# Attention with turned scores: row maxima turned alone and added in PSUM, value product in column tiles, inverse by exp(-ln)

### What is the reference?

```python
def _attn(q, k, v):
    s = jnp.einsum('bhqd,bhkd->bhqk', q, k) * SCALE
    p = jax.nn.softmax(s, axis=-1)
    return jnp.einsum('bhqk,bhkd->bhqd', p, v)
# q = _ln(x @ Wq + bq), k = _ln(y_main @ Wk + bk), k_dca = _ln(y_dca @ Wkv_dca[k]), per head
ctx = _attn(qT, k.transpose(0, 2, 1, 3), v.transpose(0, 2, 1, 3))
ctx_dca = _attn(qT, k_dca.transpose(0, 2, 1, 3), v_dca.transpose(0, 2, 1, 3))
ctx = ctx + DCA_WEIGHT * ctx_dca      # after both go back to (b, s1, 256)
return ctx @ Wo + bo
...
x = x + jnp.tanh(g_xattn[1]) * _L1_xattn_ref(_layernorm(x), ctx_1024, ...)
```

### Which lines change?

- The scores are made twice: once as before (tokens x keys), now only for the maxima, and once turned (keys x tokens), in 128-column matmuls that leave their accumulation open.
- The negated maxima of a group are turned by one transpose, copied out by ScalarE, and added to the turned scores in PSUM by 8 matmuls with four rows each (`ind` against `mT`). ScalarE takes one exponential over 512 columns for each of two banks.
- The exponentials lie as keys x tokens, so they are not turned or copied. The value product has the values as the stationary side, 32 columns wide, each head in a column tile of its own (`ps[32 * j:32 * j + 32, ...]`), and once more with `ones` for the denominators.
- The inverse of the denominators is Exp(-Ln) on ScalarE, and one VectorE multiplication for each group gives the turned context. The output projection takes 4 blocks of `wo`, whose rows the host repeats for the two softmaxes.
- `keep_up` before the query transposes goes from 6 to 9 matmuls, the one after the first scores from 4 to 2. A load `ind` is new, `wo` is twice as long.

```diff
-W_0, W_DT, W_F, W_Q, W_S, W_T, W_M = 4, 2, 5, 6, 0, 4, 6
...
+W_0, W_DT, W_F, W_Q, W_S, W_T, W_M = 4, 2, 5, 9, 0, 2, 6
...
-        wo = sb("wo", [P, K2, D])
+        wo = sb("wo", [P, HGS, D])
...
-        vst_all = sb("vst", [P, (T2 * H + SIDE - 1) * VW])
-        vst = vst_all[:, 0:T2 * H * VW].rearrange("p (t h c) -> p t h c", t=T2, h=H)
+        vst = sb("vst", [P, T2, H, VW])
+        ones = sb("ones", [P, T2, 2, HD])
         kk = sb("kk", [P, T2, H, HD])
...
         sm = diag[:, :, :, :].rearrange("p t n c -> p (t n c)")
-        prob = sm[:, 0:2 * HG * L].rearrange("p (i b a k) -> p i b a k", i=2, b=2, a=2)
-        probT = sm[:, 2 * HG * L:4 * HG * L].rearrange("p (i b a t q) -> p i b a t q", i=2, b=2, a=2, t=T2)
-        rec = sb("rec", [P, H, 2])
-        opr = ksq[:, :, :, :].rearrange("p t h c -> p (t h c)").rearrange("p (h w c) -> p h w c", h=H, w=2)
-        ctok = sb("ctok", [P, H, HD])
-        cT = sb("cT", [P, K2, P])
+        prob = sm.rearrange("p (g b a t q) -> p g b a t q", g=HGS, b=2, a=2, t=T2)
+        rec = sb("rec", [P, 2, 2, P])
+        oT = ksq[:, :, :, :].rearrange("p t h c -> p (t h c)").rearrange("p (g q) -> p g q", g=HGS)
         bT = xT
         rt = sb("rt", [P, 6, E])
         rk = sb("rk", [P, 2, E, E])
         rs = sb("rs", [P, 1])
         mth = sb("mth", [P, NG, INTER])
         ma = sb("ma", [P, 2, INTER])
+        ind_in = mth[:, :, :].rearrange("p a c -> p (a c)")[0:64 + HG, 0:4 * P].rearrange("p (a t c) -> p a t c", a=2, t=T2)
         hg = csb[:, :, :].rearrange("p n l -> p (n l)")[:, 0:MM * P]
...
-        TPB = (4, 5)
-        CTB, WOB = (0, 1), 5
-        PV = (2, 3)
+        MTB = 4
+        STB = (2, 3)
+        PV = (5, 0, 1, 5)
+        WOB = 4
+        FILL = 7
         GB = (2, 3, 4, 5, 1)
 
...
+                g.memset(ones[:, 0, 1, :], 0.0).then_inc(sem["pool_const"], 1)
+                g.memset(ones[:, 0, 0, :], 1.0).then_inc(sem["pool_const"], 1)
                 loaded(g, "start")
-
-                g.memset(vst[:, 0, :, HD:HD + 1], 1.0).then_inc(sem["pool_const"], 1)
                 for i in range(2):
-                    mask = vec[:, V_MM + i:V_MM + i + 1].rearrange("p (a c) -> p a c", a=1).to_broadcast([P, H, 1])
-                    c = i * (HD + 1) + HD
-                    g.tensor_copy(vst[:, 1, :, c:c + 1], mask).then_inc(sem["pool_const"], 1)
+                    mask = vec[:, V_MM + i:V_MM + i + 1].to_broadcast([P, HD])
+                    g.tensor_copy(ones[:, 1, i, :], mask).then_inc(sem["pool_const"], 1)
+                g.memset(mx[:, :, :], 0.0).then_inc(sem["zeros"], 1)
+                yield T["conv"]
                 yield T["conv"]
                 g.wait_ge(sem["pool_const"], 1)
                 g.wait_ge(sem["zvar"], 1)
...
                 a.activation(qT[:, 0:HP // 2, :], ps[:, 4, :].rearrange("p (j c) -> p j c", j=HP // 2), ACT.Copy).then_inc(sem["qT"], 1)
-                def exponentials(g):
-                    for b in range(2):
-
-                        a.wait_ge(sem["mx"], 4 * g + 2 * b + 2)
-                        a.wait_ge(sem["less"], 2 * g + b + 1)
-                        for i in range(2):
-
-                            h = HG * g + 2 * i + b
-                            a.activation(prob[:, g % 2, b, i, 0:MAIN], ps[:, SPAIR[g % 2][b], i * L:i * L + MAIN], ACT.Exp, bias=mx[:, h, 0:1]).then_inc(sem["prob"], 1)
-
-                        a.activation(prob[:, g % 2, b, :, MAIN:L], prob[:, g % 2, b, :, MAIN:L], ACT.Exp).then_inc(sem["prob"], 1)
-
-                def turned(g):
+                def exponentials(g, b):
+                    a.wait_ge(sem["sT_ps"], 2 * g + b + 1)
+                    a.activation(prob[:, g, b].rearrange("p a t q -> p (a t q)"), ps[:, STB[b], :], ACT.Exp).then_inc(sem["prob"], 1)
+
+                def reciprocals(g):
                     if g >= 2:
-                        a.wait_ge(sem["pv"], g - 1)
-                    for b in range(2):
-                        if (g, b) not in TURN_V:
-                            a.wait_ge(sem["pT_ps"], 2 * g + 1 + b)
-                            a.activation(probT[:, g % 2, b].rearrange("p a t q -> p (a t q)"), ps[:, TPB[b], :], ACT.Copy).then_inc(sem["pT"], 1)
+                        a.wait_ge(sem["oT"], g - 1)
+                    a.wait_ge(sem["pv"], g + 1)
+                    a.activation(rec[:, g % 2, 0, :], ps[:, PV[g], P:2 * P], ACT.Ln).then_inc(sem["den"], 1)
+                    a.wait_ge(sem["den"], g + 1)
+                    a.activation(rec[:, g % 2, 1, :], rec[:, g % 2, 0, :], ACT.Exp, scale=-1.0).then_inc(sem["rec"], 1)
                 for g in range(HGS):
                     yield T["attn"] + 16 + 4 * g
-                    exponentials(g)
-                    if g < 2:
-                        turned(g)
-                for g in range(2, HGS):
-                    turned(g)
+                    a.wait_ge(sem["mT_ps"], g + 1)
+                    if g >= 2:
+                        a.wait_ge(sem["sT_ps"], 2 * g - 2)
+                    a.activation(mT[:, g % 2, :], ps[:, MTB, 0:P], ACT.Copy).then_inc(sem["mT"], 1)
+                    exponentials(g, 0)
+                    if g >= 2:
+                        reciprocals(g - 2)
+                    exponentials(g, 1)
+                reciprocals(HGS - 2)
+                reciprocals(HGS - 1)
                 yield T["attn"] + 32
                 table(SET_TANH)
-                for k in range(K2):
-                    a.wait_ge(sem["cT_ps"], k + 1)
-                    a.activation(cT[:, k, :], ps[:, CTB[k], 0:P], ACT.Copy).then_inc(sem["cT"], 1)
 
                 yield T["moe"] + 2
...
+                a.activation(ind[:, :, :, :], ind_in, ACT.Copy).then_inc(sem["act_const"], 1)
                 yield T["scan"] + T["d"] * 10
                 scale(qwb.rearrange("p a c -> p (a c)"), qwb.rearrange("p a c -> p (a c)"), HD ** -0.5)
...
-                    if g < HGS:
-
-                        v.wait_ge(sem["s_ps"], g + 1)
-                        b0 = SPAIR[g % 2][0]
-                        sc = ps[:, b0:b0 + 2, :].rearrange("p b (a c) -> p b a c", a=2)
-                        mh = mx[:, HG * g:HG * g + HG, :].rearrange("p (a b) w -> p b a w", b=2)
-                        for b in range(2):
-                            for w, (k0, k1) in ((1, (MAIN, L)), (0, (0, MAIN))):
-                                v.tensor_reduce(mh[:, b, :, w], sc[:, b, :, k0:k1], AX_X, ALU.max, negate=True).then_inc(sem["mx"], 1)
-                            if g >= 2:
-                                v.wait_ge(sem["pT_ps"], 2 * (g - 2) + b + 1)
-                            v.wait_ge(sem["mx"], 4 * g + 2 * b + 1)
-                            v.tensor_tensor(prob[:, g % 2, b, :, MAIN:L], sc[:, b, :, MAIN:L], mh[:, b, :, 1:2].to_broadcast([P, 2, L - MAIN]), ALU.add).then_inc(sem["less"], 1)
-                    if g >= HGS:
-
-                        i = g - HGS
-                        s = slice(HG * i, HG * i + HG)
-                        v.wait_ge(sem["pv"], i + 1)
-                        o = ps[:, PV[i % 2], 0:HG * SIDE * VW].rearrange("p (h x) -> p h x", h=HG)[:, :, 0:VW].rearrange("p h (w c) -> p h w c", w=2)
-                        v.reciprocal(rec[:, s, :], o[:, :, :, HD]).then_inc(sem["o_step"], 1)
-                        v.wait_ge(sem["o_step"], 2 * i + 1)
-                        r = rec[:, s, :].rearrange("p h (w c) -> p h w c", c=1).to_broadcast([P, HG, 2, HD])
-                        v.tensor_tensor(opr[:, s], o[:, :, :, 0:HD], r, ALU.mult).then_inc(sem["o_step"], 1)
-                        v.wait_ge(sem["o_step"], 2 * i + 2)
-                        v.tensor_tensor(ctok[:, s, :], opr[:, s, 0], opr[:, s, 1], ALU.add).then_inc(sem["ctok"], 1)
+                def normalised(g):
+                    v.wait_ge(sem["rec"], g + 1)
+                    v.tensor_tensor(oT[:, g, :], ps[:, PV[g], 0:P], rec[:, g % 2, 1, :], ALU.mult).then_inc(sem["oT"], 1)
+                v.wait_ge(sem["zeros"], 4)
+                for g in range(HGS):
+                    yield T["attn"] + 14 + 2.5 * g
+                    v.wait_ge(sem["s_ps"], g + 1)
+                    b0 = SPAIR[g % 2][0]
+                    sc = ps[:, b0:b0 + 2, :].rearrange("p b (a c) -> p b a c", a=2)
+                    most = mx[:, g, :].rearrange("p (b x) -> p b x", b=2)
+                    for w, (k0, k1) in enumerate(((0, MAIN), (MAIN, L))):
+                        v.tensor_reduce(most[:, :, 2 * w:2 * w + 2], sc[:, :, :, k0:k1], AX_X, ALU.max, negate=True).then_inc(sem["mx"], 1)
+                for g in range(HGS):
+                    yield T["attn"] + 24 + 2.5 * g
+                    normalised(g)
                 yield T["attn"] + 36
                 v.wait_ge(sem["wo_ps"], 1)
...
-                for i, c in ((0, 0), (1, HD + 1)):
+                for i, c in ((0, 0), (1, HD)):
```

(227 more changed lines are left out.)

### What does the profiler show before the change?

How to read it: one execution, slowest core, us unless ns; L and a number is a source line. 1 busy time by engine, 2 the same in 40 slices (tenths; PEclk the granted TensorE clock), 3 DMA queues, 4 the chain that set the end, 5 groups by cost and what they waited for, 6 DMA issues and landing times.

```text
span 127.1 us, 1730 instructions; the slowest of 8 cores (124.7 to 127.1 us)
## 1 busy us (share of the span) xinstructions
PE 104.7 (82%) x574; PEld 82.6 (65%) x574; DVE 89.7 (71%) x191; ACT 59.9 (47%) x142; POOL 54.0 (42%) x60
## 2 busy tenths in 40 slices
PE   6999926999806999576779958779999799999991
PEld 5777405798705888444568746566999576677780
DVE  0088998969999568998899976769972427753401
ACT  4369907557174939930014616239875112241510
POOL 8619997998289535984466920000000010000000
PEclk9999997556995559999999999999999999999999
DMA  3999999930000000000000999300000000000001
GB/s 110 201 286 296 334 325 314 350 127 3 0 3 0 0 0 3 0 0 0 0 5 0 288 319 363 164 5 0 0 3 5 0 0 0 0 0 0 0 0 41
DMA packets 2904, 11.26 MB, mean 89 GB/s; under 512 B 456, under 2 KB 968, under 8 KB 2512
## 3 DMA queue, kind: packets, MB, share of 16 engines
q1 hardware_dynamic: 2752, 11.03, 27.1%
q10 hardware_dynamic: 144, 0.14, 0.3%
HBM read 11.03 MB, written 0.13 MB: 88 GB/s over the span
## 4 chain that ended last, share of the span: by engine, by line
PE 49%; DVE 30%; ACT 9%; issue 7%; POOL 2%; DVEq 0%; POOLq 0%
PE ps L1239 9%; PE ps L1057 6%; PE ps L1171 6%; PE ps L1226 5%; DVE arena L721 5%; PE ps L998 3%; PE ps L1037 2%; PE ps L992 2%; PE ps L1059 2%; DVE arena L914 2%; PE ps L1074 2%; PE ps L1160 2%; ACT L440 2%; DVE sp L676 2%; ACT diag L530 2%
## 5 line engine op out<-in xcount | busy, mean ns | idle before, releaser
L721 DVE TENSOR_TENSOR_SCAN arena<-arena,ps 128x512 f32<-128x512 f32 x16 | 19.2, 1209 | 4.3 <-PE ps L1057 3.2
L487 ACT ACTIVATE arena<-dt_sb,negA 128x255 f32<-128x255 f32 x32 | 14.4, 499 | 13.8 <-DVE arena L721 9.8
L356 POOL TENSOR_TENSOR pb<-arena,csb 128x256 f32<-128x256 f32 x16 | 15.1, 944 | 9.2 <-DVE arena L721 4.9
L363 POOL TENSOR_TENSOR lr<-lv,mhalf 128x1 f32<-128x1 f32 x3 | 1.9, 626 | 31.6 <-DVE lv L640 31.6
L1057 PEld LDWEIGHTS ps<-diag,duT 128*128 128x128 f32 x64 | 12.5, 277 | 1.0 <-issue 0.2
L1057 PE MATMUL ps<-diag,duT 128*128 128x128 f32 x64 | 12.7, 365 | 0.0
L1239 PE MATMUL ps<-arena,xT 128*128 128x352 f32 x40 | 12.6, 461 | 0.0
L992 PE MATMUL ps<-cst 128*128 128x256 f32 x52 | 12.5, 381 | 0.0
L1074 PE MATMUL ps<-pb,cst 128*128 128x256 f32 x32 | 11.7, 458 | 0.8 <-POOL pb L356 0.8
L992 PEld LDWEIGHTS ps<-cst 128*128 128x128 f32 x52 | 9.6, 190 | 1.3
L1239 PEld LDWEIGHTS ps<-arena,xT 128*128 128x128 f32 x40 | 7.4, 190 | 3.4
(11 more groups left out here) (201 smaller groups left out, 223.8 us busy)
## 6 DMA issues: line engine op xcount, KB each, us to landing
arena<-in_w SPq DMA_DIRECT2D x2, 1760.0 KB, 11.4
w2s<-in_w SPq DMA_DIRECT2D x1, 1792.0 KB, 18.5
arena<-in_w_gu SPq DMA_DIRECT2D x3, 512.0 KB, 9.8
arena<-in_w_dn SPq DMA_DIRECT2D x1, 768.0 KB, 13.3
kv_bias<-in_kvb SPq DMA_DIRECT2D x1, 640.0 KB, 10.6
wq<-in_w_q SPq DMA_DIRECT2D x1, 384.0 KB, 14.4
row<-in_rows SPq DMA_DIRECT2D x1, 340.0 KB, 9.3
st_in<-in_start SPq DMA_DIRECT2D x1, 289.5 KB, 3.1
```

The source lines that it names most:

```text
L356: g.tensor_tensor(pb[:, n % 3], hb[:, n % 3, :, L - OWN:], c, ALU.mult).then_inc(sem["p"], 1)
L487: a.activation(dA[:, n % 3, e, 1:L], dt_sb[:, e, 1:L], ACT.Exp, scale=negA[:, e, n:n + 1]).then_inc(sem["dA"], 1)
L721: v.tensor_tensor_scan(flat(hb[:, n % 3]), flat(dA[:, n % 3]), ps[:, DBU[n % 3], :], 0.0, ALU.mult, ALU.add).then_inc(sem["h"], 1)
```

### How fast was the old version?

| | |
|---|---|
| median of 3 runs | 129.14 us (128.47 to 129.51) |
| the profiled execution, its own time | 128.91 us |
| its span, slowest core (core 5) | 127.1 us |
| spans of the 8 cores | 124.7 to 127.1 us, granted TensorE clock 0.917 to 0.932 |
| busy: TensorE / its weight loads / VectorE / ScalarE / GpSimd | 104.7 / 82.6 / 89.7 / 59.9 / 54.0 us |
| first scores matmul starts | 83.85 us |
| last value-product matmul ends in the chain | 98.59 us |
| output projection (L1197) ends in the chain | 100.85 us |
| granted clock from 76 to 104 us | 1.00 |
| TensorE busy in 84 to 88, 88 to 92, 92 to 96, 96 to 100 us | 3.84, 3.96, 4.00, 3.23 of 4.00 us |

### What was expected?

TensorE was taken to bound the kernel where the change acts: +3.5 us of its work, -0.5 at the start, -0.6 in the tail and +0.3 of filling made about +2.7 us, so 131.8 us, range 127.5 to 138.5 us.

### Did it help?

Change in run time: +4.2%.

The changed kernel took 134.55 us (median of 4 runs, 132.59 to 134.74), the kernel before 129.19 us (128.47 to 129.51): a ratio of 1.042, 95% interval 1.036 to 1.048. Predicted were 131.8 us; slower was right, the size was not (+5.4 us against +2.7 us). How many cores lose their clock in the attention varies from run to run (in two of the four, three or four cores ended at 124.8 to 125.4 us, as early as cores of the kernel before), and the slowest core sets the time.

A forecast was written before the change was run, and what follows sets the result against it.

The forecast's parts named there:

- Every added matmul priced at full clock: Attention on TensorE: 32 turned-score and 32 four-row matmuls at about 0.12 us each, value-product records at 0.055 us.
- The new value product, 7.0 us by half overlap: Value product on TensorE: 128 records of 128 columns, column tiles halving the step from 0.11 to 0.055 us, so 7 us.
- the strongest way to the other side: Value product: four column tiles overlap fully, 0.027 us a record, 3.5 us in all, and the kernel ends near 128.3 us.
- Turned scores and four-row matmuls, 3.5 us for each kind: Attention on TensorE: 32 added matmuls of each kind, 128 columns, about 0.12 us each, some 3.5 us a kind.
- TensorE's sum, 14 us against 10.5: Attention on TensorE: 3.5 + 3.5 + 7.0 us of new work replaces 10.5 us, that is +3.5 us.
- ScalarE hides behind TensorE: Attention: ScalarE's exponentials, copy and short steps, about 8 us in all, were to be hidden by TensorE's work.
- Less filling after the first scores, -0.5 us: Start of the attention: one more turn and copy cost 0.4 us, about 0.9 us of filling goes, so -0.5 us.
- A shorter tail, -0.6 us: End of the kernel: loses a transpose, a copy and most of the projection, gains Ln and Exp, about -0.6 us.
- Longer filling before the query transposes, 0.3 us: Before the query transposes: the longer filling may cost 0.3 us.

### Why was the prediction wrong?

The main cause of the measured outcome is TensorE's clock. In the profiled execution of the changed kernel it falls from 2.4 to 1.2 GHz on every core in the attention, on the slowest from about 89 to 106 us, while TensorE is busy for 4.00 of every 4 us. The stage from the first scores to the end of the projection takes 22.7 us there instead of 17.0. With nothing altered but two filling matmuls, which nobody reads, put back after the first scores, the clock stayed at 1.00 on all cores and the kernel took 129.65 instead of 134.55 us; before the change it took 129.19 us. It needs two parts of the change together: the old attention with the new, shorter filling took 129.2 us, and the new attention with the short filling but with 128-row matmuls for its four-row ones took 129.15 us (one of its ten executions had one late core, at 133.3 us); with the four-row ones kept and the 48-row ones taken over 128 rows it took 129.54 us. The Trainium skill, in TensorE: Matmul & The Clock Gate, Part 1, says that the gate is set by how busy the engine has lately been. Busy as the profile counts it does not decide here: the clock fell after a stretch at 3.62 of 4 us and stayed low at 4.00 of 4, and in the old attention with less filling it held at 2.45 of 4. The measurement decides, and what it shows is that, behind the short filling, matmuls over few rows did not hold the clock where matmuls over 128 rows did. Behind the longer filling the same few-row matmuls ran at 1.00 for more than 11 us, so few rows alone are not enough. Whether the rows count or the time that the 128-row forms add (0.44 us in each group of four heads), and why 0.86 us of filling decides over the whole stage, stays open.

Point by point:

- **Every added matmul priced at full clock.** This is the step that failed. The prediction took the level of the stage before (1.00) for granted, though the change put 48-row and four-row matmuls in the place of 128-row ones and cut the filling. Missed: 4.9 us, the difference that the filling put back makes. The stage at half clock took 22.7 us, against an estimate of 16.4 us at full clock (17.2 us with the filling put back, less its 0.86 us), so the clock alone is some 6.3 us.
- **The new value product, 7.0 us by half overlap.** Mis-sized. At full clock 32 records took 1.01 us, four groups about 4.0 us. Records of 0.11 us each, one behind the other, would be 3.5 us a group, so the four column tiles overlap almost fully. The Trainium skill, in TensorEngine Tiling (Array Packing), Theoretical Speedup, gives up to 4 times for a dimension of at most 32; the trace agrees, with 3.5 / 1.01 = 3.5 times. The case that the prediction called the strongest way to the other side (full overlap, the kernel near 128.3 us) held for this term, and still did not bring the time there.
- **Turned scores and four-row matmuls, 3.5 us for each kind.** Too dear: 8 took 0.60 us, so 2.4 us for each kind, plus waits of some 0.5 us in two of the groups. The price, 0.12 us, came from four matmuls in one row tile, and it holds there: the first three start at 31.09, 31.25 and 31.36 us. What was missed is that four of each eight use one row tile and four the other, and overlap: their records start two by two, 0.01 us apart, with 0.11 us from pair to pair. Over 128 rows the same eight start one by one and take 1.04 us.
- **TensorE's sum, 14 us against 10.5.** By the two points above it is 2.4 + 2.4 + 4.0 = 8.8 us at full clock: 1.7 us less than before, not 3.5 more. The sum also leaves out the turns of the maxima of the three later groups, 0.26 us each.
- **ScalarE hides behind TensorE.** Not quite: in the kernel with the filling put back TensorE waits for exponentials in the turned scores of two groups (some 0.5 us each), and, four records into the last value product, it stands idle for 0.45 us behind two exponentials and the inverse between them. These 1.4 us and the 0.8 us of turns are more than the 1.7 us, and with its filling back the change gains nothing at full clock (17.2 us for the stage, 17.0 before; the whole kernel at a ratio of 1.0037, interval 1.0009 to 1.0065). With the short filling and a full clock the stage would be some 0.6 us shorter than before, by the estimate above; no run shows it.
- **Less filling after the first scores, -0.5 us.** Not shown: in the old attention the same cut left the stage at 17.0 us, as VectorE and ScalarE lead there, and in the new one the clock fell with it.
- **A shorter tail, -0.6 us.** Right in sign, half in size: from the last value product to the end of the projection 2.26 us before, 1.92 us with the filling back. The prediction had most of the projection go away; in fact all four of its blocks stand behind the last value product, though two of them had their input at 98.46 us, before its last 28 records began at 98.67 us.
- **Longer filling before the query transposes, 0.3 us.** A little more, some 0.5 us: in the changed kernel the stacked queries are ready at 82.06 us, and the 18 records end at 82.59 us, where before the transposes followed 0.08 us behind.

So the direction came out right by luck. With the measured prices at full clock the same sum, -1.7 - 0.5 - 0.6 + 0.3, would have said 2.5 us faster. A value product priced 3 us too high and few-row matmuls priced 2.2 us too high stood in for part of a clock loss that was not in the sum at all.

### What carries over to other kernels?

When a change puts matmuls over few rows in the place of matmuls over all rows, ask first whether the clock survives: look at the granted clock of the stage on all cores, not at the busy share, and price the stage at either level. Here 0.86 us of unread 128-row matmuls ahead of the first four-row ones was worth 4.9 us, and even the 128-row form of those matmuls, dearer by 0.44 us a group, was worth 5.4 us. When taking a price from a row of the trace, ask also whether the new work will stand in one tile or in several: here two row tiles made eight matmuls 0.60 instead of 1.04 us, and four column tiles made a value product 1.01 instead of 3.5 us. Then waits for ScalarE and whatever stands behind the last group set the end.

### What did the runs show of the hardware that I had not expected?

- The clock stayed at half for over 13 us on five cores, in stretches in which TensorE was busy for 4.00 of every 4 us. On the slowest it came back at about 106 us, while the projection ran over 128 rows (103.7 to 106.7 us). On the seven others it came back while the last value products ran back to back in their column tiles, before the projection; on three of them it had been low for less than 4 us.
- Eight float32r matmuls of 128 columns at full clock took 0.60 us, with 4 rows as with 48 rows, when four stood in each of two row tiles, and 1.04 us over 128 rows. In one row tile matmuls of 48 rows started 0.16 us and then 0.11 us after each other, and so did those of 128 rows: what saved time was the overlap of the two tiles, not the few rows.
- Float32 matmuls of 128 columns in four column tiles took 1.01 us for 32 records at full clock, 0.03 us each, and 1.86 us at half clock.
- Eight cores with one program lost the clock at different moments: three of them more than 4 us after the others, which made 126.5 to 126.9 us of what was 129.4 to 132.9 us on the rest.
